# x's signs taken before the turn, the q/k bias on TensorE, one block instead of two, and transfers cut for 16 queues, in an eight-core audio tower

## The chip, the cores and the metric

The program runs on all 8 cores of one Trainium2 chip. Each core takes 8 of the 64 batch elements, with no exchange between cores. The metric is the device time in microseconds (us) of the slowest core.

## The reference, cut to what matters

x has shape (64, 250, 128). Three layers follow each other; N is 248 tokens and C 64 channels.

```python
h = (conv1d(sign(x), sign(kernel)) + bias - moving_mean) * rsqrt(moving_var + eps) + beta   # 3 taps, 128 -> 64
z = layernorm(h);  q, k, v = z @ w_qkv.T + b_qkv                                          # 8 heads of 8
a = [q.k * scale, (q.k)**2 * riem_scale, (qr(q).Q . qr(k).Q)**2 * grassman_scale]         # 24 planes
a = softmax(conv_w . batchnorm(a) + conv_b);  h = h + (a @ v) @ w_proj.T + b_proj
z2 = layernorm(h);  H = gelu(z2 @ W1 + b1);  gates = softmax(H @ Wg + bg)                 # 8 experts
h = h + gates[best] * (H @ Wd[best] + bd[best])
```

## The kernel before, in words

A core holds 8 batch elements as NP = 4 pairs. A pair has 4 token tiles of 124 rows (NT). All pairs are kept in SBUF from one end to the other. The program has two blocks, and at the end of a block every engine waits for all the others. Each engine works through its own instructions in the order in which they are written; semaphores join them.

**The first block, called the front here (lines 146 to 464).** SyncE loads x of pairs 0, 1 and 3 and then the packs of constants "weights", "halved" and "late"; ScalarE loads "urgent", "masks" and x of pair 2. One load of x has 125 partitions (XT), two tokens of 128 channels in each. Then the pairs go through a pipeline (line 193 gives the order: each step has a lag). TensorE turns x as float32 (turn_x, line 221), VectorE takes the signs out of PSUM (signs, line 419), and TensorE convolves with 12 small matmuls (line 233). VectorE scales and takes mean and variance (norms, lines 426 to 435), ScalarE takes the root, VectorE the reciprocal, and GpSimd forms z (lines 365 and 369). TensorE turns z (line 246), ScalarE and VectorE split it into a high and a low part (zh, line 310; zl, line 445), and TensorE projects to q and k (lines 258 to 260). VectorE adds the bias while it copies q and k to SBUF (keep_qk, line 452). TensorE multiplies q and k with themselves (grams, line 269), and VectorE keeps the blocks of each head (own_blocks, line 460). Beside this, ScalarE and GpSimd round the weights of the later stages and form what the rounding lost (lines 293 to 299 and 343): whi and wlo for the features, wlh, wll, y_parts and w1h for the experts. SyncE moves zh and zl into stacked rows zs (line 133), pair by pair; those of the last pair come at the beginning of the second block.

**The second block, its prologue.** TensorE gathers the blocks of all heads into one tile with 32 small matmuls (line 878). VectorE then runs the elimination that stands for the QR factors (grassmann, lines 1598 to 1694), 128 matrices beside each other, step after step, each step waiting for the one before. Between its steps VectorE forms the first four products of raw features (first_product, line 1595) when TensorE has them (lines 756 and 757). After it come the factors of the mixing (mixing and constant_shift, lines 1546 to 1571), the 32 small matmuls of line 898, the pieces of line 597, the three G features (line 762) and their products (line 1461). Then the six tiles of the first two heads are made: ScalarE scales one part into PSUM (scaled, line 969), VectorE adds the other (mixed, line 1418), ScalarE or VectorE rounds (Fh, lines 1124 and 1427), and GpSimd or VectorE forms the low part (Fl, lines 1207 and 1434). The parts alternate between two PSUM banks.

**The slots.** 4 pairs of 16 slots follow. A slot computes the scores of 124 tokens and two heads with 18 matmuls (line 809), their row maxima (line 1514), exponentials (line 1033), turns (line 824) and sums over v (line 839), and each engine also does in it the tiles of the next two heads, the features of the next pair and what ends the pair before. In slot 12 of the first pair GpSimd forms the low part of W1 (low_first_layer).

**The epilogue.** The experts run over the 16 token tiles (lines 731 and 734). SyncE stores each pair with one transfer from 124 partitions (line 681). The store of pair 2 waits for GpSimd, that of pair 3 for VectorE's last residual (line 1387).

## Time and profile before

| What | Time |
|---|---|
| Median of 3 runs | 324.97 us (324.9 to 326.21) |
| The profiled execution itself | 325.97 us |
| Its span on the slowest core, core 5 | 324.2 us |
| Spans of all cores | 322.4 to 324.2 us |
| Busy: TensorE matmul / VectorE / ScalarE / GpSimd | 272.4 / 270.9 / 207.8 / 193.1 us |
| Mean granted clock of TensorE, core 5 | 0.934 |

A row of the profile says how long an engine was busy with an instruction or a group. PE is TensorE, PEld its weight loads, DVE VectorE, ACT ScalarE, POOL GpSimd and SP SyncE; a q behind a name means the engine's queue. Matmuls overlap, so that several that follow each other take less than the sum of their durations. The granted clock (PEclk) is a share of full speed: 1.00 is 2.4 GHz and 0.50 is 1.2 GHz.

### The profile page before, as it was taken

The numbers are of one execution on the slowest core, as the hardware profiler recorded it, in microseconds if no ns is written. First come the engines' busy times: TensorE is split into PE (matmuls) and PEld (weight loads), VectorE is DVE, ScalarE is ACT, GpSimd is POOL, SyncE is SP. The second block draws the span as 40 slices with busy tenths as digits, with TensorE's granted clock in tenths as the row PEclk, the third lists the DMA queues.
The fourth block names the chain that finished last, engine by engine and source line by source line (L and its number), as shares of the span: only waits on it lengthen the run. The fifth ranks groups of instructions, "written<-read, shape, count | busy, mean of one in ns | idle before, by whom it ended". The sixth has DMA issues, their size and how long they took to land.

```text
span 324.2 us, 6560 instructions; the slowest of 8 cores (322.4 to 324.2 us)
## 1 busy us (share of the span) xinstructions
PE 272.4 (84%) x2388; PEld 251.2 (78%) x2388; DVE 270.9 (84%) x616; ACT 207.8 (64%) x422; POOL 193.1 (60%) x227
## 2 busy tenths in 40 slices
PE   0497822379999899999999989999999999999970
PEld 0396622359898798898998889889899998699960
DVE  1476889799999999998999999999999763578882
ACT  2044430658788688888687888868787768845530
POOL 6058001767945879756756794585565444358892
PEclk9999955557999999999999999999999999999996
DMA  4813100000000000000000000000000000000002
GB/s 114 238 65 80 33 1 0 2 0 2 0 2 0 2 3 0 2 1 2 2 1 2 0 2 0 3 1 3 2 0 2 0 2 2 2 2 0 2 16 47
DMA packets 6075, 5.17 MB, mean 16 GB/s; under 512 B 4404, under 2 KB 5660, under 8 KB 6044
## 3 DMA queue, kind: packets, MB, share of 16 engines
q1 hardware_dynamic: 5501, 4.17, 5.1%
q10 hardware_dynamic: 543, 0.59, 0.7%
q8 instruction: 19, 0.31, 0.4%
q14 instruction: 12, 0.10, 0.1%
HBM read 3.24 MB, written 0.51 MB: 12 GB/s over the span
## 4 chain that ended last, share of the span: by engine, by line
PE 48%; DVE 25%; issue 7%; POOL 6%; ACT 2%; DVEq 0%; POOLq 0%
PE ps L809 25%; PE ps L734 6%; PE ps L824 6%; DVE Fh L1427 5%; DVE fx L1418 4%; POOL Fl L1207 4%; PE ps L839 3%; DVE nmax L1514 2%; DVE fkh L1444 2%; PE ps L762 1%; PE ps L731 1%; DVE Fl L1434 1%; PE ps L757 1%; PE ps L756 1%; POOL mbh L597 1%
## 5 line engine op out<-in xcount | busy, mean ns | idle before, releaser
L1207 POOL TENSOR_TENSOR Fl<-fx,Fh 128x496 fp32r<-128x496 f32 x80 | 101.2, 1268 | 61.7 <-DVE Fh L1427 61.5
L809 PE MATMUL ps<-fkh,Fh 128*124 128x248 f32 x384 | 72.7, 298 | 7.6 <-ACT Fh L1124 4.6
L1418 DVE SCALAR_TENSOR_TENSOR fx<-fg,mix,ps 128x496 f32<-128x496 f32 x96 | 69.0, 720 | 1.1 <-ACT ps L969 1.0
L809 PE MATMUL ps<-fkh,Fl 128*124 128x248 f32 x384 | 66.7, 283 | 2.2 <-POOL Fl L1207 2.1
L969 ACT ACTIVATE ps<-fq,mix 128x496 f32<-128x496 f32 x96 | 65.5, 684 | 4.0 <-DVE fx L1418 3.9
L809 PE MATMUL ps<-fkl,Fh 128*124 128x248 f32 x384 | 65.9, 281 | 0.0
L809 PEld LDWEIGHTS ps<-fkh,Fh 128*124 128x124 f32 x384 | 55.0, 190 | 10.2 <-issue 4.9
L1033 ACT ACTIVATE prob<-ps,nmax 124x248 f32<-124x248 f32 x128 | 52.6, 464 | 13.5 <-DVE nmax L1514 13.3
L1427 DVE CAST Fh<-fx 128x496 fp32r<-128x496 f32 x93 | 57.7, 620 | 0.0
L809 PEld LDWEIGHTS ps<-fkh,Fl 128*124 128x124 f32 x384 | 54.0, 188 | 3.7 <-POOL Fl L1207 3.3
L809 PEld LDWEIGHTS ps<-fkl,Fh 128*124 128x124 f32 x384 | 54.2, 189 | 0.0
L1042 ACT COPY probT<-ps 124x496 f32<-124x496 f32 x62 | 35.6, 574 | 28.7 <-PE ps L824 28.4
L1514 DVE TENSOR_REDUCE nmax<-ps 124x2 f32<-124x496 f32 x64 | 42.7, 667 | 10.7 <-PE ps L809 10.6
L824 PE MATMUL ps<-masks,prob 124*124 124x124 f32 x256 | 38.4, 272 | 0.8 <-ACT probT L1042 0.8
L824 PEld LDWEIGHTS ps<-masks,prob 124*124 124x124 f32 x256 | 28.2, 139 | 7.2 <-issue 6.4
L839 PE MATMUL ps<-probT,vx 124*9 124x248 f32 x256 | 16.4, 374 | 0.4 <-DVE probT L1396 0.4
L1190 POOL TENSOR_TENSOR fg<-fg 124x256 f32<-124x256 f32 (+2 forms) x16 | 15.3, 957 | 0.6
L221 PE MATMUL ps<-masks,xt 125*128 125x125 f32 x16 | 4.3, 425 | 12.2 <-DMA masks<-in_masks 7.6
L221 PEld LDWEIGHTS ps<-masks,xt 125*128 125x128 f32 x16 | 3.0, 223 | 12.9 <-DMA masks<-in_masks 7.6
L734 PE MATMUL ps<-wlh,Fl 128*124 128x264 f32 (+1 forms) x64 | 13.0, 284 | 0.0
L734 PE MATMUL ps<-wll,Fh 128*124 128x264 f32 (+1 forms) x64 | 12.9, 283 | 0.0
L734 PE MATMUL ps<-wlh,Fh 128*124 128x264 f32 (+1 forms) x64 | 12.8, 282 | 0.0
(231 smaller groups left out, 488.6 us busy)
## 6 DMA issues: line engine op xcount, KB each, us to landing
halved<-in_halved SPq DMA_DIRECT2D x1, 936.0 KB, 12.4
xt<-in_x SPq DMA_DIRECT2D x3, 250.0 KB
late<-in_late SPq DMA_DIRECT2D x1, 644.0 KB, 13.3
zs<-zh SPq DMA_DIRECT2D x8, 62.0 KB, 2.1
zs<-zl SPq DMA_DIRECT2D x8, 62.0 KB, 2.3
out_dram<-h_all SPq DMA_DIRECT2D x4, 124.0 KB
weights<-in_weights SPq DMA_DIRECT2D x1, 256.0 KB, 13.8
xt<-in_x ACTq DMA_DIRECT2D x1, 250.0 KB
```

What stands on the lines that cost most here:

```text
L734: mm = pe.matmul(dst, hp[:, g % 2, c, at:at + NT], w_[:, c, lo:hi], start=False, stop=hp is hidh and w_ is wlh and c == 1)
L809: mm = pe.matmul(dst, F_[:, u % 2, o, ft, b * N + t * NT:b * N + (t + 1) * NT], k_[:, par, ft, b * N:(b + 1) * N], start=n == 0, stop=n == ...
L824: mm = pe.transpose(ps[0:NT, T_BANK, at:at + NT], prob[:, tb, o, mt * NT:(mt + 1) * NT], ident[0:NT, 0:NT])
L839: mm = pe.matmul(ps[SLOT * j:SLOT * j + VW, O_BANK, b * N:(b + 1) * N], vx[:, par, 2 * b + mt, OG * og + j, :], probT[:, b, mt, j, :], sta ...
L969: nc.scalar.activation(part(n), fq[:, (par + shift) % 2, ft, :], ACT.Copy, scale=mix[:, 0, ft, head:head + 1]).then_inc(part_ready, 1)
L1033: ins = nc.scalar.activation(prob[:, sp_, o, :], ps[0:NT, score_bank(S), o * N:(o + 1) * N], ACT.Exp, bias=nmax[:, sp_, o:o + 1])
L1042: nc.scalar.copy(probT[:, b, :, j:j + UH, t * NT:(t + 1) * NT], ps[0:NT, T_BANK, 0:2 * UH * NT].rearrange("p (m o n) -> p m o n", m=2, o=U ...
L1190: gp.tensor_tensor(chosen[:, k, 0:m, 0:n], chosen[:, k, 0:m, 0:n], chosen[:, k, 0:m, n:2 * n], ALU.add).then_inc(halved, 1)
L1207: gp.tensor_tensor(Fl[:, u % 2, o, ft, :], fx[:, k % 4], Fh[:, u % 2, o, ft, :].bitcast(F32), ALU.subtract).then_inc(lo_ready[True], 1)
L1418: nv.scalar_tensor_tensor(out=fx[:, k % 4], in0=fg[:, (par + shift) % 2, ft, :], scalar=mix[:, 1, ft, head:head + 1], in1=part(n), op0=ALU ...
L1427: nv.tensor_copy(Fh[:, u % 2, o, ft, :], fx[:, k % 4]).then_inc(hi_ready, 1)
L1514: nv.tensor_reduce(nmax[:, sp_], ps[0:NT, score_bank(S), 0:PW].rearrange("p (o n) -> p o n", o=UH), AX.X, ALU.max, negate=True).then_inc(n ...
```

## The change

- **Loads.** x comes as rows 0 to 111 of each pair, and one transfer brings rows 112 to 124 of all four. "urgent" is cut into "chan" and "kconv", "halved" into "wf" and "wall". SyncE's order is x0, the rest, x1, x3, weights, wf, late, wall; ScalarE's is chan, masks, kconv, x2.
- **Signs.** VectorE takes them in SBUF from float32 to bfloat16, TensorE turns bfloat16 against a bfloat16 identity, and ScalarE copies the turned signs out of PSUM (keep_x).
- **Bias.** One more matmul for each half of a pair adds the q/k bias in PSUM (ones2 by qkb), and ScalarE, instead of VectorE, copies q and k out.
- **One block.** The front becomes functions that the engines call at the beginning of their prologues, with an order written out by hand. Tiles of the second block are now allocated beside those of the first.
- **Moved into the front.** The products of Q1, Q2 and Q3, the reciprocals and factors of the mixing (some of them on GpSimd and ScalarE), the identity of the elimination, and the gather.
- **Moved behind the front.** Rounding wall, y_bias and w1: ScalarE's part during the elimination, GpSimd's low parts in slots 12 to 15 of the first pair (low_experts).
- **Matmuls whose results nobody reads.** 12 and then 2 of 512 columns at the start of the front (keep_busy), and groups of 496 columns on zeros around and during the elimination (write_zeros).
- **First tiles.** Parts 2, 3 and 4 get banks of their own, ScalarE rounds all six tiles, and the table of the exponential is loaded during the elimination.
- **Stores.** Rows 0 to 111 and 112 to 123 apart; for the last pair the second goes through ScalarE's queue.

```diff
+X_MAIN, OUT_MAIN = 112, 112
...
     "masks": (("ident", 128), ("bmask", H), ("dmask", D), ("eye8", D * D)),
-    "urgent": (("chan", 4 * C), ("kconv", TAPS * C)),
+    "chan": (("chan", 4 * C),),
+    "kconv": (("kconv", TAPS * C),),
...
+                eng.dma_start(xt[0:X_MAIN, p].rearrange("p (b t) c -> p b (t c)", b=2),
+                              x[2 * p:2 * p + 2].rearrange("b (p t) c -> p b (t c)", t=2)[0:X_MAIN]).then_inc(x_in[p], 16)
...
+                eng.dma_start(xt[X_MAIN:].rearrange("p q (b t) c -> p (q b) (t c)", b=2),
+                              x.rearrange("b (p t) c -> p b (t c)", t=2)[X_MAIN:]).then_inc(x_rest, 16)
...
+                load_x(sp, 0)
+                load_x_rest(sp)
+                for p in (1, 3):
+                    load_x(sp, p)
+                for pack in ("weights", "wf", "late", "wall"):
+                    load(sp, pack)
+                for p in range(NP):
+                    for k, ready in enumerate((zh_ready, zl_ready)):
+                        sp.wait_ge(ready, p + 1)
+                        stack_rows(sp, p, k)
...
+            def front_tensor(pe, product, gather):
+                def keep_busy(n, bank):
+                    for _ in range(n):
+                        pe.matmul(ps[:, bank, :], busy[:, 0:128], busy[:, 128:], start=True, stop=True)
...
+                    for k in range(4):
+                        mm = pe.transpose(ps[:, X_BANK + p, :].bitcast(BF16)[:, k * CIN:k * CIN + XT], sgn[:, p, k, :],
+                                          ident16[0:XT, 0:XT])
+                    mm.then_inc(xT_ready, 1)
...
+                    for b in range(2):
+                        dst = ps[0:NT, Y_BANK + p, b * 4 * C:(b + 1) * 4 * C]
+                        at = slice(b * NT, (b + 1) * NT)
+                        pe.matmul(dst, ones2[:], qkb[:], start=True, stop=False)
+                        pe.matmul(dst, zl[:, p, at], wqkh[:], start=False, stop=False)
+                        pe.matmul(dst, zh[:, p, at], wqkl[:], start=False, stop=False)
+                        mm = pe.matmul(dst, zh[:, p, at], wqkh[:], start=False, stop=True)
+                    mm.then_inc(qk_ready, 1)
...
+                pe.wait_ge(busy_ready, 1)
+                keep_busy(12, Y_BANK + NP - 1)
+                pe.wait_ge(ident_ready, 1)
+                turn_x(0)
+                keep_busy(2, Y_BANK + NP - 1)
+                conv(0)
+                turn_x(1)
+                turn_x(2)
+                conv(1)
+                turn_x(3)
+                conv(2)
+                turn_z(0)
+                conv(3)
+                project(0)
+                turn_z(1)
+                grams(0)
+                project(1)
+                pe.wait_ge(zs_in[0], 64)
+                pe.wait_ge(act_hi, HI_Q)
+                pe.wait_ge(pool_step, POOL_Q_DONE)
+                product(T_Q1)
+                turn_z(2)
+                grams(1)
+                project(2)
+                pe.wait_ge(own_ready, 1)
+                product(T_Q2)
+                turn_z(3)
+                grams(2)
+                project(3)
+                product(T_Q3)
+                grams(3)
+                gather()
...
+                def keep_x(p):
+                    act.wait_ge(xT_ready, p + 1)
+                    nc.scalar.copy(xs[:, p, :].rearrange("c (b n t) -> c b t n", b=2, t=2),
+                                   ps[:, X_BANK + p, :].bitcast(BF16)[:, 0:4 * CIN]
+                                   .rearrange("c (b t n) -> c b t n", b=2, t=2)[:, :, :, 0:XT]).then_inc(xs_ready, 1)
...
+                def keep_qk(p):
+                    act.wait_ge(qk_ready, p + 1)
+                    nc.scalar.copy(qk[:, 4 * p:4 * p + 4, :].rearrange("p t c -> p (t c)"), ps[0:NT, Y_BANK + p, :]
+                                   ).then_inc(qk_kept, 1)
...
+                for pack in ("chan", "masks", "kconv"):
+                    load(act, pack)
+                load_x(act, 2)
+                table_load()
+                channel_std()
+                keep_x(0)
+                keep_x(1)
+                keep_x(2)
+                qk_weights()
+                deviation(0)
+                keep_x(3)
+                split_z(0)
+                high_weights(Q_COLS)
+                deviation(1)
+                keep_qk(0)
+                high_weights(KV_COLS)
+                split_z(1)
+                keep_tops(0)
+                deviation(2)
+                mixing_roots()
+                keep_qk(1)
+                keep_q1()
+                split_z(2)
+                keep_tops(1)
+                deviation(3)
+                keep_qk(2)
+                split_z(3)
+                keep_tops(2)
+                keep_qk(3)
+                keep_tops(3)
...
+                norm(0)
+                norm(1)
+                pool.wait_ge(act_hi, HI_Q)
+                subtract(wlo[0:C, Q_COLS], cst["wf"][0:C, Q_COLS], whi[0:C, Q_COLS].bitcast(F32))
+                assert steps[0] == POOL_Q_DONE, steps[0]
+                norm(2)
+                scale_factors()
+                norm(3)
+                twin_factor()
+                pool.wait_ge(act_hi, HI_KV)
+                subtract(wlo[0:C, KV_COLS], cst["wf"][0:C, KV_COLS], whi[0:C, KV_COLS].bitcast(F32))
+                assert steps[0] == POOL_KV_DONE, steps[0]
...
+                def signs(p):
+                    if p == 0:
+                        dve.wait_ge(x_rest, 16)
+                    dve.wait_ge(x_in[p], 16)
+                    nv.tensor_scalar(sgn[:, p], xt[:, p], 0.0, 0.5, ALU.is_ge, ALU.subtract).then_inc(sgn_ready, 1)
...
+                nv.memset(busy[:], 1.0).then_inc(busy_ready, 1)
+                offset()
+                identity()
+                signs(0)
+                kernel_signs()
+                signs(1)
+                signs(2)
+                norms(0)
+                inverse(0)
+                signs(3)
+                low_bias()
+                norms(1)
+                inverse(1)
+                split_z(0)
+                norms(2)
+                inverse(2)
+                split_z(1)
+                own_blocks(0)
+                norms(3)
+                inverse(3)
+                split_z(2)
+                own_blocks(1)
+                place_identity()
+                split_z(3)
+                own_blocks(2)
+                product(T_Q2)
+                shift_sums()
+                own_blocks(3)
+                product(T_Q3)
+                mixing()
...
+        FIRST_BANKS = {T_Q1: 4, T_Q2: 0, T_Q3: 5, T_K1: 3, T_K3: 0, T_G1: 3, T_G2: 0, T_G3: 1}
+        FIRST_PARTS = {2: SIDE, 3: M_BANK, 4: T_BANK}
+        FIRST_FREED = {5: 2, 6: 1}
...
+            def store(eng, g, rows):
+                eng.dma_start(out[2 * g:2 * g + 2].rearrange("b (t p) c -> p (b t) c", t=2)[rows],
+                              h_all[rows, tiles(g), :]).then_inc(stored, 16)
...
-                                     h_all[:, tiles(g), :]).then_inc(stored, 16)
-                    sp.wait_ge(stored, 16 * NP)
+                        store(sp, g, slice(0, OUT_MAIN))
+                        if g < NP - 1:
+                            store(sp, g, slice(OUT_MAIN, NT))
+                    sp.wait_ge(stored, 16 * 2 * NP)
...
+                    def write_zeros(n):
+                        for _ in range(n):
+                            pe.matmul(ps[:, O_BANK, 0:PW], w1l[C:, 0, 0:128], zs[C:, 0], start=True, stop=True)
...
+                        product(T_K1)
+                        product(T_K2)
+                        product(T_K3)
+                        gather_tops()
+                        write_zeros(8)
+                        product(T_V)
+                        for d in range(4, D):
+                            pe.wait_ge(b_step, SIGNS_BEGUN + 4 * d)
+                            write_zeros(3)
+                        write_zeros(4)
+                        m_products()
+                        write_zeros(8)
+                        for k in (T_G1, T_G2, T_G3):
+                            product(k)
+                        write_zeros(8)
...
+                        for n in range(3):
                             scaled(0, n, 0)
-
-                        for n in range(FT):
-                            act.wait_ge(mixed_ready, n + 1)
-                            nc.scalar.copy(Fh[:, 0, 0, tile_of(0, n)[-1], :], fx[:, n]).then_inc(hi_ready, 1)
-                            scaled(0, n + PART_BANKS, 0)
-                        for n in range(FT + PART_BANKS, 8):
-                            scaled(0, n, 0)
+                        act.wait_ge(m_split, 4)
+                        scaled(0, 3, 0)
+                        feature(PROLOGUE.index(T_G1), T_G1, 0, 0)
+                        act.wait_ge(side_free, PROLOGUE.index(T_G1) + 1)
+                        scaled(0, 4, 0)
+                        for n in range(TILES):
+                            high(n)
+                            if n in (2, 3, 5):
+                                scaled(0, {2: 5, 3: 6, 5: 7}[n], 0)
...
+                        act.wait_ge(res_on_dve, 1)
+                        store(act, NP - 1, slice(OUT_MAIN, NT))
...
+                    def low_experts(n):
+                        if n == 0:
+                            pool.wait_ge(expert_hi, EXPERT_W1)
+                            for t in range(2):
+                                at = slice(t * C, (t + 1) * C)
+                                gp.tensor_tensor(w1l[at, t], cst["w1"][at], w1h[at].bitcast(F32), ALU.subtract
+                                                 ).then_inc(w1_low, 1)
+                                pool.wait_ge(w1_low, t + 1)
+                        elif n < 3:
+                            gp.tensor_tensor(wll[:, n - 1], wl[:, n - 1], wlh[:, n - 1].bitcast(F32), ALU.subtract
+                                             ).then_inc(wall_low, 1)
+                        else:
+                            at = slice(Y_LOW, Y_LOW + 1)
+                            pool.wait_ge(wall_low, 2)
+                            pool.wait_ge(lo_ready[True], lows(0, tile_stepped(NS - 1) - 1, True))
+                            gp.tensor_tensor(y_parts[at], cst["y_bias"][at], y_parts[at].bitcast(F32), ALU.subtract
+                                             ).then_inc(wall_low, 1)
+                            pool.wait_ge(wall_low, 3)
...
-                            low(0, n - 1, 0)
+                        for n in range(3, TILES):
+                            low(0, n, 0)
...
                         low(0, 2, 0)
                         for n in range(FT + 1, TILES + 1):
                             mixed(0, n, 0)
-                            high(0, n - 1, 0)
```

## Rows read from the trace of the kernel before

**Rows 1.** Chain of work that ended last, share of the span by engine.

```profile
PE 48%; DVE 25%; issue 7%; POOL 6%; ACT 2%; DVEq 0%; POOLq 0%
```

**Rows 2.** Stretches: length, each engine's busy us (instructions), PEclk, DMA share, GB/s.

```profile
71.00:310.00 239.00, 232.89 (x2056) 216.19 (x2056) 213.94 (x408) 180.66 (x361) 156.97 (x169) 0.99 0.01 1
```

**Rows 3.** Busy time by stretch while x and the packs land.

```profile
9.00:10.00 1.00, 0.00 (x0) 0.00 (x0) 0.49 (x1) 0.00 (x0) 0.00 (x0) 1.00 1.16 301
```

**Rows 4.** Timeline of the front: start, us, engine, line, out<-in, count, [idle before].

```profile
14.43 0.42 DVE L426 TENSOR_TENSOR h_all<-ps,aff 124x256 f32<-124x256 f32 x1 [0.18 <-PE ps L238]
15.41 0.36 DVE L435 BATCH_NORM_AGGREGATE mv<-moments 124x2 f32<-124x6 f32 x4
15.88 1.09 PE L221 MATMUL ps<-masks,xt 125*128 125x125 f32 x4 [1.49 <-DMA xt<-in_x]
22.86 0.42 DVE L426 TENSOR_TENSOR h_all<-ps,aff 124x256 f32<-124x256 f32 x1
24.10 0.41 PE L260 MATMUL ps<-wqkh,zh 128*124 128x256 f32 x1
24.12 0.38 DVE L445 TENSOR_TENSOR zl<-ps,zh 128x248 fp32r<-128x248 f32 x1
24.67 0.68 DVE L452 TENSOR_TENSOR qk<-ps,weights 124x512 f32<-124x512 f32 x1
...
25.59 0.28 PE L260 MATMUL ps<-wqkh,zh 128*124 128x256 f32 x1
```

**Rows 5.** Timeline of the front's end and the elimination's beginning.

```profile
27.59 2.42 POOL L343 TENSOR_TENSOR wll<-halved,wlh 128x1040 fp32r<-128x1040 f32 x1
30.09 1.27 POOL L343 TENSOR_TENSOR y_parts<-late,y_parts 1x520 fp32r<-1x520 f32 x1
30.59 0.29 DVE L460 TENSOR_TENSOR prod<-ps,masks 128x128 f32<-128x128 f32 x1 [0.18 <-PE ps L269]
31.87 2.09 PE L878 MATMUL ps<-masks,prod 64*64 64x8 f32 x32 [1.33 <-PEq L200]
34.06 0.22 DVE L1602 COPY gw<-ps 128x64 f32<-128x64 f32 x1 [0.67 <-PE ps L878]
36.73 0.73 DVE L1595 SCALAR_TENSOR_TENSOR fq<-ps,late,qa 128x496 f32<-128x496 f32 x1
```

**Rows 6.** Granted clock where it falls and where it rises.

```profile
39.00:40.00 1.00, 0.09 (x1) 0.00 (x0) 0.93 (x5) 0.36 (x2) 0.50 (x1) 0.50 0.00 0
77.00:78.00 1.00, 1.00 (x11) 1.00 (x10) 0.97 (x2) 0.00 (x0) 1.00 (x3) 1.00 0.00 0
```

**Rows 7.** Timeline from the last sums of the elimination to the first scores.

```profile
52.46 0.93 PEld L898 LDWEIGHTS ps<-masks,probT 64*64 64x64 f32 x16 [0.21 <-DVE probT L1694]
55.75 0.32 DVE L1704 CAST mch<-ps 128x64 fp32r<-128x64 f32 x2
57.30 0.57 PE L762 MATMUL ps<-qs,mbh 128*128 128x248 f32 x1 [3.81 <-DVE mbl L597]
61.09 1.37 DVE L1418 SCALAR_TENSOR_TENSOR fx<-fg,mix,ps 128x496 f32<-128x496 f32 x2
70.43 0.72 DVE L1418 SCALAR_TENSOR_TENSOR fx<-fg,mix,ps 128x496 f32<-128x496 f32 x1
70.58 1.24 POOL L1207 TENSOR_TENSOR Fl<-fx,Fh 128x496 fp32r<-128x496 f32 x1 [0.35 <-DVE Fh L1427]
```

**Rows 8.** Waits between 110 and 136 us.

```profile
POOL Fl L1207 <- DVE Fh L1427: 5.3, 10, 1.4
```

**Rows 9.** The end: timeline, SyncE's waits, stretch 320 to 321, and zs transfers.

```profile
318.08 1.18 SPq L681 DMA_DIRECT2D out_dram<-h_all  x2
...
SPq L669 <- DMA out_dram<-h_all: 4.5, 1, 4.5
...
320.00:321.00 1.00, 0.00 (x0) 0.00 (x0) 0.00 (x0) 0.00 (x0) 0.00 (x0) 0.50 0.27 55
...
DMA to landing us min/median/max: 2.0/2.1/3.1
```

More of the change, by code:

```diff
@@ L137, in audio_tower @@
         with ExitStack() as st:
[L138 removed]
+            for pack in ("chan", "kconv", "weights", "wf"):
                 hold(pack, st)
@@ L332, in _, with front_vector, linker @@
+            def front_vector(dve, product, place_identity, shift_sums, mixing):
+                nv = nc.vector
+                def linker(done):
                     steps = [0]
```

688 lines of the change are left out of this document (335 added, 353 removed).

## The prediction

> **What bounds the kernel now.** I read the stretches of busy time first, then the timeline of the first 80 us and of the last 8, then the waits. The span has three parts. From 71 to 310 us TensorE is busy for 232.9 of 239 us at a granted clock of 0.99 [rows 2], and it holds the largest share of the chain that ended last, 48% [rows 1]. The change hardly touches these slots. The head, up to 71 us, is a string of handovers: loads, the front, a barrier, the elimination on VectorE, the first tiles. The tail is the last store. So the change is worth what the head and the tail lose, if the slots don't give it back. I work on the profiled execution: a span of 324.2 us in a time of 325.97, which is 1.0 above the median of 324.97. The sum is a difference, and I take it off the median.
>
> **Term A, the front up to the gather.** Before, the first pair's norms begin at 14.43 [rows 4]. TensorE still waited for x of the third pair at 15.88 [rows 4], while the queues moved 301 GB/s at best [rows 3]. Now x (1.0 MB) and the three packs issued beside it (328 KB) stand ahead of everything else. At 301 GB/s that is 4.4 us; from about 2 us, with a microsecond for completion, all x is there by about 8, and x0 with its rest by about 5.5. Then follow for pair 0 its signs (I take 0.6, nearest the other passes over 500 columns), the turn, the copy by ScalarE (0.6) and the convolution (1.9 with its offset): norms begin at about 9.0. The 12 matmuls of keep_busy, 512 columns each, take 12 x 0.43 = 5.1 us at 1.2 GHz. They start when VectorE has filled their tile, at about 1.5, and end at about 6.6, where the first turn is ready, so they cost next to nothing. If the tile came a microsecond later, they would cost that microsecond.
>
> The end of the front does not follow by all of this 5.4 us, since the later pairs are held by the engines. Before, pair 3 took from 22.86 (its norms) to 30.88 (its own_blocks), 8.0 us [rows 4, 5]. I keep this latency: TensorE gains from a higher clock and pays for the bias matmuls (8 x 0.12 to 0.2 = 1.0 to 1.7 us in all). What is new is the spacing of pairs. VectorE has for each pair norms 1.35 (14.43 to 15.77), the reciprocal with its wait for the root about 0.5, signs 0.6, zl 0.38 and own_blocks 0.29, that is 3.15 us. It no longer adds the bias (0.68 [rows 4], now 0.6 on ScalarE). Shared out over four pairs it also has low_bias, the identity, the product of Q2 and the shift sums, together 2.6 us. That makes 3.8 a pair. So own_blocks of pair 3 end at 9.0 + 3 x 3.8 + 8.0 = 28.4, the 32 small matmuls take 2.1 as before [rows 5], and VectorE copies gw at about 31.0 with hand-over gaps, against 34.06 [rows 5]. The barrier (30.88 to 31.87) is gone in this. **A = 3.0 us.** The bounds are wide. VectorE's own work up to the end of the front (four pairs, and the pieces that are not theirs) is about 15.5 us from 9.0, with the gather not before 26.7, so A is at most 7.4. From the other side ScalarE is in order: deviation(2) stands behind keep_qk(0), and deviation(3) behind keep_qk(1) and keep_q1. A round is root, reciprocal, zl 0.4, project, keep_qk 0.6, keep_q1 0.7, zh 0.35, tops 0.4, about 4.8 us where TensorE runs at 1.2 GHz; that ends at 9.0 + 14.4 + 8.0 + 2.2 = 33.6, and A is 0.5. ScalarE would then also hold pair 0 for the weights pack, which stands behind x.
>
> **Term B, two products leave the elimination.** The products of Q2 and Q3 stood between its steps, 0.73 us each [rows 5], on a chain where each step waits for the one before. Q2's now lies in the front (counted in A), Q3's beside the gather, which takes 2.1 us on TensorE while VectorE does that product and the mixing (1.0). **B = 1.5 us**, between 0.8 (if the gather is there before the mixing ends) and 1.5.
>
> **Term C, mixing and shift leave the chain.** Before, VectorE worked on them until 55.75, when it turned to the M products [rows 7]. TensorE began the second half of these at 52.46 and needed about 1.1 us, so they were ready at 53.5. The wait for TensorE is what is late next. **C = 55.75 - 53.5 = 2.2 us**, and not less than 1.5 if matmuls on zeros stand ahead of the M products.
>
> **Term D, from the M products to the slots.** Call the copy of M time 0. G1 can start at 1.55 (57.30 - 55.75), and the last pieces come at 3.1. At 2.4 GHz G3 is done by about 3.75, the two G products follow one another from 3.15, and the first mixed tile starts at 4.6; before, it was 5.34 (61.09 [rows 7]). Then VectorE has four tiles of 0.73, one low part (0.7 to 1.5) and three tiles, and reaches the eighth at 11.2. Before, with rounding on it, it was there at 70.43, which is 14.7 [rows 7]: 3.5 earlier. GpSimd's low part of the sixth tile ends at about 12.8 against 16.1 (70.58 + 1.24): 3.3. Scores of slot 0 then wait for GpSimd, not for TensorE, and end at about 13.2. **D = 3.3 us**, at 2.4 GHz. The clock is what this rests on. Before, it fell to 0.50 at 39, after the gather, two groups of products and small matmuls, and came back by 77 [rows 6], after several us in which TensorE had no gap. Now 8 matmuls on zeros follow the gather of tops, and 3 stand in each of the last four steps. Matmuls of the same shape took 0.41 at 24.10 and 0.28 at 25.59 [rows 4], so that groups of zeros cost 1.8 us for 8 at the high clock (496 columns each) and 3.4 at the low one. The group before G has 1.55 us of cover. At the high clock it costs 0.25; at the low one 1.85, and the G matmuls 1.1 more. Then D is about 0.5.
>
> **Term E, the tail.** SyncE issues the stores of pairs 2 and 3 between 318.08 and 319.26 and waits for them for 4.5 us; meanwhile the queues are at 0.27 of their time and move 55 GB/s [rows 9], what four of 16 would give. Transfers of 64 rows (zs, 62 KB) land in 2.1 us [rows 9]. With 124 KB a pair spread over all queues, 3.7 us of data become about 1, and one more issue on SyncE (0.3) goes off. **E = 2.5 us**, between 0 (if the writes' own latency is what it waits for) and 2.9. The Trainium skill (DMA: Bandwidth & Descriptors, Why a DMA increments its semaphore by 16 and not by 1) says that a copy is spread over the largest number up to 16 that divides the row counts, which would be 4 for 124 rows, 5 for 125 and 16 for 112; by it E is whole. The same page (Rules for kernel authors) advises against cutting a transfer into two by partitions, since both halves go over the same queues; if that held here, E and the earlier x would be worth nothing and the time 2.5 us higher. The 0.27 speaks for the first of these rules.
>
> **Term F, what is given back.** Rounding left the front: GpSimd's 2.42 and 1.27 us [rows 5] are now in slots 13 to 15 of the first pair, beside low parts that TensorE needs at the next unit. GpSimd waited 5.3 us for VectorE's rounding from 110 to 136 [rows 8], which covers it in amount but not in place. **F = -1.0 us**, between 0 and -3.7. Without its cover it would be -3.7.
>
> **Sum.** 3.0 + 1.5 + 2.2 + 3.3 + 2.5 - 1.0 = 11.5, and 324.97 - 11.5 = **313.5 us**.
>
> **Rivals.**
> - **R1, the front is bound by ScalarE's order.** A is 0.5, the rest stands: 316.0. For it: ScalarE takes over 8 copies of 0.6 us and each root waits behind a copy of another pair. Against: 2.05 us of rounding leave it, and TensorE's projections should be faster.
> - **R2, the clock is low after the elimination all the same.** D is 0.5: 316.3; with R1, 318.8. For it: T_V waits for VectorE, and TensorE has about 3 us with nothing to do before it. Against: 12 matmuls on zeros close to one another follow.
> - **R3, the front is better than I think**, near VectorE's own work: A is 7, 309.5. For it: TensorE and the loads stop being the brake. Against: the round through ScalarE.
> - **R4, slower than before: the slots lose clock.** If all cores reach the slots with TensorE denser and earlier, and the granted clock of 71 to 310 drops, each per cent costs 2.3 us; from 5% on the change is slower (at 0.90 instead of 0.99: 313.5 + 23 = 337). Against it stands that all cores already run these slots at 0.99 to 1.00. The Trainium skill (TensorE: Matmul & The Clock Gate, Part 1) has a limiter that takes a die to 13/16 once three cores run dense matmuls; the trace before doesn't agree, as it shows none of it in 239 us.
>
> **How the numbers follow.** The forecast, 310.5 to 315.5, has 0.53; R1 0.17, R2 with or without R1 0.12, R3 0.13, R4 0.02, and no gain from the head at all 0.03. The range for 8 in 10 is 308.5 to 318.5. A measurement here can tell about 0.5% (1.6 us) from no change. Faster by more than that: 0.94; within it 0.03; slower 0.03.
>
> **What would show each step.** A: the first norms at 9 and the copy of gw at 31; R1 would show VectorE's reciprocal waiting for ScalarE's root for 2 us and more. B: no 496-column product between the elimination's steps until K2. C: VectorE waiting for TensorE ahead of the M copy, and no mixing there. D: PEclk at 1.00 from 39 to 76, and 4.6 us from the copy of M to the first mixed tile. E: SyncE's last wait near 2 us. F: waits of TensorE for Fl at slot 16. The forecast is wrong if the slots, counted from the first scores to the last row maximum, change by more than 2 us.

## The result, and the profile after

The changed kernel takes **327.32 us** (median of 7 runs, 326.51 to 327.87) against 325.0 (7 runs, 324.82 to 326.21). The ratio is 1.006, 95% interval 1.0044 to 1.0076: slower by 0.6%. The forecast was 313.5, faster, and the range ended at 318.5. Direction and size are both wrong. One execution each of act_order (346.18 us) and clock_held (347.11), in which the cores of one die show a lower granted clock than the others, is left out of their figures below.

The page after, its span and two rows of the 40 slices:

```profile
span 324.7 us, 6700 instructions; the slowest of 8 cores (322.3 to 324.7 us)
PE   6789959979899898999999989999999999899990
PEclk9655955658999999999999999999999999999998
```

The slots are as dense as before. What changed lies in the first ten slices, where the clock of this core now falls three times: between 11 and 12 us, between 41 and 42, and between 65 and 66. The same landmarks in VectorE's timelines, each a mean over the 8 cores of the profiled execution, split the time. gw is the tile on which the elimination works, the spread is the last thing that it writes (probT), and M is the tile mch that TensorE's M products give:

| us | before | after | predicted gain, gain |
|---|---|---|---|
| first norms begin | 14.08 | 10.43 | |
| from there to the copy of gw | 18.89 | 24.49 | A: 3.0, **-2.0** with the row above |
| to the last spread (elimination) | 17.92 | 16.64 | B: 1.5, 1.3 |
| to the copy of M | 3.76 | 3.04 | C: 2.2, **0.7** |
| to the first row maximum | 17.88 | 17.62 | D: 3.3, **0.3** |
| to the last row maximum (slots) | 200.70 | 204.04 | F: -1.0, **-3.3** |
| to the last residual | 43.84 | 43.76 | |
| from there to the end (core 5) | 6.06 | 3.39 | E: 2.5, 2.7 |

The last row is core 5 alone. The changes sum to +0.3 us in the profiled executions. That of before lay 1.0 above its median and that of after 0.8 below its own, which makes 2.1 of the 2.3 between the medians. The cores of after also lie further apart: its stretch from norms to gw took 23.7 to 26.1 us by core, against 18.5 to 19.6, and the slowest core counts.

**The front.** VectorE's timeline of after on core 5, cut to the rows that the argument needs, and ScalarE's beside it (start, duration, what it did, and in brackets the idle time ahead of it and what ended it):

```profile
10.43 0.42 DVE L586 TENSOR_TENSOR h_all<-ps,aff 124x256 f32<-124x256 f32 x1
12.52 0.18 DVE L601 RECIPROCAL rstd<-rstd 124x4 f32<-124x4 f32 x1 [0.76 <-ACT rstd L397]
13.92 0.43 DVE L586 TENSOR_TENSOR h_all<-ps,aff 124x256 f32<-124x256 f32 x1
16.74 0.18 DVE L601 RECIPROCAL rstd<-rstd 124x4 f32<-124x4 f32 x1 [1.48 <-ACT rstd L397]
17.14 0.41 DVE L586 TENSOR_TENSOR h_all<-ps,aff 124x256 f32<-124x256 f32 x1
21.28 0.18 DVE L601 RECIPROCAL rstd<-rstd 124x4 f32<-124x4 f32 x1 [2.81 <-ACT rstd L397]
21.87 0.41 DVE L586 TENSOR_TENSOR h_all<-ps,aff 124x256 f32<-124x256 f32 x1
26.19 0.18 DVE L601 RECIPROCAL rstd<-rstd 124x4 f32<-124x4 f32 x1 [2.99 <-ACT rstd L397]
30.47 0.42 DVE L611 TENSOR_TENSOR zl<-ps,zh 128x248 fp32r<-128x248 f32 x1 [3.29 <-ACT zh L401]
33.98 0.29 DVE L617 TENSOR_TENSOR prod<-ps,masks 128x128 f32<-128x128 f32 x1 [0.49 <-PE ps L328]
36.56 0.23 DVE L1835 COPY gw<-ps 128x64 f32<-128x64 f32 x1 [0.91 <-PE ps L1060]
...
19.45 0.59 ACT L406 COPY qk<-ps 124x512 f32<-124x512 f32 x1 [2.73 <-PE ps L318]
20.96 0.29 ACT L397 ACTIVATE rstd<-mv,ln_eps 124x4 f32<-124x4 f32 x1
23.92 0.59 ACT L406 COPY qk<-ps 124x512 f32<-124x512 f32 x1 [2.28 <-PE ps L318]
25.87 0.29 ACT L397 ACTIVATE rstd<-mv,ln_eps 124x4 f32<-124x4 f32 x1
```

The root of pair 2 (20.96) stands behind ScalarE's copy of q and k of pair 0 (19.45), which waited 2.73 us for TensorE's projection. VectorE's reciprocal waits for that root, and the norms of pair 3 (21.87) stand behind the reciprocal. One round through four engines carries one pair. This is what R1 said would show it.

**The clock and the zeros.** Stretches of after on core 5 (length, busy time of each engine with its count, granted clock, DMA share, GB/s), and TensorE's timeline around the products of M:

```profile
10.00:11.00 1.00, 0.43 (x8) 0.43 (x9) 0.88 (x3) 0.62 (x1) 0.00 (x0) 1.00 0.96 368
12.00:31.00 19.00, 16.39 (x115) 13.91 (x114) 7.64 (x40) 7.63 (x21) 9.03 (x17) 0.50 0.28 74
32.00:42.00 10.00, 9.32 (x101) 7.53 (x99) 7.81 (x39) 6.35 (x11) 0.51 (x1) 0.99 0.11 22
44.00:62.00 18.00, 16.59 (x74) 13.17 (x75) 11.86 (x54) 5.20 (x11) 4.02 (x4) 0.50 0.01 2
63.00:65.00 2.00, 1.57 (x7) 0.93 (x6) 1.96 (x4) 0.89 (x2) 0.60 (x2) 1.00 0.01 4
66.00:76.00 10.00, 8.91 (x34) 7.53 (x35) 9.13 (x12) 8.07 (x15) 9.29 (x10) 0.50 0.00 0
```

```profile
47.27 7.11 PE L1047 MATMUL ps<-zs,w1l 64*128 64x496 f32 x16 [0.31 <-DVE q L1908]
54.31 1.88 PE L1081 MATMUL ps<-masks,probT 64*64 64x8 f32 x32
56.12 3.67 PE L1047 MATMUL ps<-zs,w1l 64*128 64x496 f32 x8
59.72 0.57 PE L935 MATMUL ps<-qs,mbh 128*128 128x248 f32 x1
```

The clock fell to 0.50 between 11 and 12 us and again behind the gather. From 44 to 62 TensorE was busy for 16.59 of 18 us, and the clock stayed at 0.50. It came back at 62 to 63, when the G products were done, and was at 0.50 again from 66 to 76, after a stretch from 64.6 to 66 without a matmul. So the zeros did not bring the clock back in time for M and G. At 0.45 us each they were themselves the path. 16 of them end at 54.4, after the last spread (53.2 to 53.6), so that all 32 M products stand behind them, and 8 more hold G1 until 59.72.

**The slots and the tail.** Low parts in the waits of before (110:136 us; who waited for whom, us in total, times, longest), then in those of after (110:142 us), and SyncE's last wait in after:

```profile
PEld ps L809 <- POOL Fl L1207: 0.6, 1, 0.6
PE ps L809 <- POOL Fl L1207: 0.4, 1, 0.4
...
POOL Fl L1429 <- DVE Fh L1664: 3.6, 7, 1.4
PEld ps L982 <- POOL Fl L1429: 2.9, 3, 1.6
PE ps L982 <- POOL Fl L1429: 2.3, 3, 1.4
...
SPq L838 <- DMA out_dram<-h_all: 1.8, 1, 1.8
```

GpSimd's wait for VectorE fell from 5.3 [rows 8] to 3.6, and TensorE's wait for GpSimd grew from 0.4 to 2.3. From row maximum 12 to row maximum 20 it takes 27.7 us where it took 24.2 (mean of 8 cores), so the 3.3 us that the slots lost lie there. From 71 to 310 us the granted clock is 0.99 as before [rows 2]. SyncE waits 1.8 us where it waited 4.5 [rows 9].

### The profile page after: what moved, and what is told of

It is laid out like the page before. It is cut to its first block, busy times and chain, and to the rows that moved or that the text cites. A ratio compares the mean times of both kernels' runs of the same rounds, so it can differ in the third digit from the quotient of the medians.

```text
span 324.7 us, 6700 instructions; the slowest of 8 cores (322.3 to 324.7 us)
## 1 busy us (share of the span) xinstructions
PE 294.9 (91%) x2450; PEld 263.9 (81%) x2450; DVE 268.5 (83%) x606; ACT 215.0 (66%) x436; POOL 196.3 (60%) x235
## 4 chain that ended last, share of the span: by engine, by line
PE 53%; DVE 22%; POOL 8%; issue 8%; ACT 4%; DMA 2%; ACTq 0%; DVEq 0%; POOLq 0%
PE ps L982 23%; PE ps L905 6%; POOL Fl L1429 6%; DVE fx L1655 5%; PE ps L997 5%; DVE Fh L1664 4%; PE ps L1047 3%; PE ps L1012 3%; DMA xt<-in_x 2%; DVE nmax L1751 2%; PE ps L935 2%; DVE fkh L1681 2%; PE ps L902 1%; PE ps L930 1%; PE ps L968 1%
## 5 line engine op out<-in xcount | busy, mean ns | idle before, releaser
L1664 DVE CAST Fh<-fx 128x496 fp32r<-128x496 f32 x90 | 59.4, 660 | 0.0
L1047 PE MATMUL ps<-zs,w1l 64*128 64x496 f32 x40 | 14.9, 538 | 0.3 <-DVE q L1908 0.3
L905 PE MATMUL ps<-wlh,Fh 128*124 128x264 f32 (+1 forms) x64 | 12.9, 282 | 0.0
L905 PE MATMUL ps<-wll,Fh 128*124 128x264 f32 (+1 forms) x64 | 12.9, 282 | 0.0
L1047 PEld LDWEIGHTS ps<-zs,w1l 64*128 64x128 f32 x40 | 10.2, 267 | 3.2 <-DVE q L1908 0.9
```

The source lines that it names most:

```text
L905: mm = pe.matmul(dst, hp[:, g % 2, c, at:at + NT], w_[:, c, lo:hi], start=False, stop=hp is hidh and w_ is wlh and c == 1)
L1047: pe.matmul(ps[:, O_BANK, 0:PW], w1l[C:, 0, 0:128], zs[C:, 0], start=True, stop=True)
L1664: nv.tensor_copy(Fh[:, u % 2, o, ft, :], fx[:, k % 4]).then_inc(hi_ready, 1)
```

## The experiments

All ratios are against the kernel before, run beside them on the same chip. Its median was 324.99 us beside the first four runs, 325.83 beside the next four and 325.0 beside the last four, so that times of different groups compare only within about 0.8 us. The diffs are shortened: several lines stand in one, and "..." marks what is left out. "To gw" is the stretch from the first norms to the copy of gw, mean of 8 cores (before 18.9, after 24.5).

| run | us | ratio, 95% interval | to gw |
|---|---|---|---|
| stores_loads_alone | 319.11 | 0.981 (0.979 to 0.983) | 17.9 |
| no_zeros | 323.26 | 0.995 (0.993 to 0.997) | 24.3 |
| experts_early | 326.08 | 1.003 (1.002 to 1.004) | 24.7 |
| act_order | 324.83 | 0.998 (0.997 to 1.000) | 22.6 |
| clock_held | 321.89 | 0.990 (0.986 to 0.993) | 23.9 |
| lag_order | 323.36 | 0.992 (0.990 to 0.995) | 25.3 |
| lag_order_bias | 322.91 | 0.991 (0.988 to 0.994) | 24.3 |
| lag_bias_experts | 320.14 | 0.983 (0.980 to 0.986) | 25.1 |
| norms_ahead | 318.76 | 0.979 (0.977 to 0.982) | 20.7 |
| norms_ahead_bias | 316.82 | 0.974 (0.971 to 0.976) | 19.2 |
| norms_ahead_experts | 314.61 | 0.967 (0.964 to 0.970) | 20.0 |
| norms_ahead_filled | 313.97 | 0.965 (0.962 to 0.968) | 19.5 |

**stores_loads_alone.** On the kernel before, only the transfers of x and of the output are cut.

```diff
-                eng.dma_start(xt[:, p]..., x[2 * p:2 * p + 2]...)
+                eng.dma_start(xt[0:112, p]..., x[2 * p:2 * p + 2]...[0:112])
+                if p == 0: eng.dma_start(xt[112:]..., x...[112:])
-                        sp.dma_start(out[2 * g:2 * g + 2]..., h_all[:, tiles(g), :])
+                        for rows in (slice(0, 112), slice(112, NT)): sp.dma_start(out[...][rows], h_all[rows, tiles(g), :])
```

> The kernel before with only the transfers of the change: x as rows 0 to 111 of each pair and one transfer of the rest, and each store cut the same way, all on their old queues. In the profile of the change the stretch from VectorE's last residual to the end of the span fell from 6.06 to 3.39 us. Theory S (the stores are worth this wherever they stand): the tail falls by 2.5 to 2.7 us here too, to 3.4 to 3.6. Theory L (the loads are worth nothing, because the front is held by its hand-overs): the first norms come 2 to 4 us earlier than 14.4, but the copy of gw comes less than 1 us earlier than before. Rival to L: with x earlier the whole front moves, and gw comes 2.5 us or more earlier. Time: 322.3 by S and L, 320 by S and the rival.

319.11 us, 5.9 below before. SyncE's last wait is 1.4 us and the stretch from the last residual to the end 3.6 instead of 6.06, so the stores give 2.5. The first norms begin at 11.04 instead of 14.08, and the copy of gw comes 4.0 us earlier. So both parts pay: theory S holds, theory L (the loads are worth nothing) does not, and its rival does. All the rest of the change together costs 8.2 us. The last store shows why, core 5:

```profile
315.00:317.00 2.00, 0.00 (x0) 0.00 (x0) 0.00 (x0) 0.00 (x0) 0.00 (x0) 0.50 0.63 124
```

The queues are busy for 0.63 of their time and move 124 GB/s, where they were at 0.27 with 55 GB/s [rows 9]. The Trainium skill (DMA: Bandwidth & Descriptors) has the two rules that the prediction weighed. By Rules for kernel authors a cut by partitions gives nothing; here the two cuts gave 5.9 us. By the rule on how many engines a copy is spread over (Why a DMA increments its semaphore by 16 and not by 1), 4 engines take 124 rows, 5 take 125 and 16 take 112; the trace agrees with this one.

**no_zeros.** After, with one matmul on zeros instead of 40.

```diff
-                        write_zeros(8)
+                        write_zeros(1)
                         product(T_V)
-                        for d in range(4, D): pe.wait_ge(b_step, ...); write_zeros(3)
-                        write_zeros(4)
                         m_products()
-                        write_zeros(8)
                         for k in (T_G1, T_G2, T_G3): product(k)
-                        write_zeros(8)
```

> The changed kernel without the groups of matmuls on zeros (one is left, ahead of T_V, which clears the bank of the sums). Theory Z (they run at 1.2 GHz, stand ahead of the M products and of G, and cost): from the last spread to the copy of M 2.3 us or less (3.03 with them on every core), from the copy of M to the first mixed tile 5.4 (7.1 with them), so the first row maximum comes 1.5 to 2.5 us earlier, and the time is 325 to 326. Rival (they are what brings the clock back early, the first unit of the slots needs it): the first tiles start earlier, but scores run at 1.2 GHz for longer, from the first mixed tile to the first row maximum it takes 12.5 instead of 10.5, and the time is 327 or more.

From spread to the copy of M 1.54 us instead of 3.04, and from there to the first row maximum 15.30 instead of 17.62: 3.8 of the 4.1 us that the time fell. On core 5 the clock is at 0.50 from 41 to 71 us without them. So the rival, by which the zeros bring the clock back early and pay for themselves, falls.

**experts_early.** After, with GpSimd's low parts of the expert weights in the elimination instead of slots 12 to 15.

```diff
                         fill_unit(2, kx[:, 2, :])
+                        for n in range(4): low_experts(n)
                         pool.wait_ge(spread_ready, 2)
...
-                        if first and s >= 12: low_experts(s - 12)
```

> The changed kernel with GpSimd's low parts of wall, y_bias and W1 formed in its prologue, during the second half of the elimination, where it had nothing to do for 12 us, instead of in slots 12 to 15 of the first pair. Theory F (these four stand between low parts that TensorE waits for): row maximum 12 to row maximum 20 takes 24.2 us again (27.0 to 28.4 in the change, 24.18 before), and the time falls by 2.5 to 3.5 us to about 324.2. Rival (GpSimd's work slows VectorE's chain by as much wherever it stands): the elimination from the copy of gw to the last spread takes 1 us or more longer than 16.64, and the time falls by less than 1.5 us. A third: the 3 us in the slots come from something else (the new allocation), and row maximum 12 to 20 stays at 27.

Slots 12 to 20 take 24.9 us instead of 27.7, nearly as before (24.2). The elimination takes 20.4 instead of 16.6. So the cost moved, as the rival had it. GpSimd and VectorE in the timeline of this run:

```profile
47.74 2.54 POOL L1491 TENSOR_TENSOR wll<-oT,wlh 128x520 fp32r<-128x520 f32 x2
47.91 1.15 DVE L1901 SCALAR_TENSOR_TENSOR tmp<-q 128x1 f32<-128x1 f32 x1
48.98 0.15 DVE L1906 RECIPROCAL inv_pivot<-signed 128x1 f32<-128x1 f32 x1
49.17 1.13 DVE L1907 SCALAR_TENSOR_TENSOR q<-tmp,inv_pivot,q 128x1 f32<-128x1 f32 x1
```

and the same step of VectorE in after, where GpSimd had nothing to do:

```profile
49.55 0.16 DVE L1902 SCALAR_TENSOR_TENSOR tmp<-q 128x1 f32<-128x1 f32 x1
49.62 0.15 DVE L1907 RECIPROCAL inv_pivot<-signed 128x1 f32<-128x1 f32 x1
49.81 0.22 DVE L1908 SCALAR_TENSOR_TENSOR q<-tmp,inv_pivot,q 128x1 f32<-128x1 f32 x1
```

One element per partition takes 1.15 us beside GpSimd and 0.16 without it, while the reciprocal, with one input, stays at 0.15. The Trainium skill (SBUF — State Buffer, Who interferes with whom) has it that a VectorE instruction with two SBUF inputs and a GpSimd instruction that reads SBUF exclude each other for a whole instruction; the trace agrees.

**act_order.** After, with ScalarE's roots ahead of its copies.

```diff
-                high_weights(Q_COLS); deviation(1); keep_qk(0); high_weights(KV_COLS); split_z(1); keep_tops(0); deviation(2); ...
+                deviation(1); high_weights(Q_COLS); deviation(2); keep_qk(0); split_z(1); keep_tops(0); high_weights(KV_COLS); deviation(3); ...
```

> The changed kernel with ScalarE's order in the front alone changed: the root of pair p + 2 is taken ahead of the copy of pair p's q and k, the rounding of whi's second part and the mixing roots come later, and keep_q1 stands behind the copy of zh. Theory O (the front is a round through ScalarE's queue: root behind copy behind projection): VectorE's waits for the root, 1.5, 2.8 and 3.0 us in the change, fall below 1 us each, and the copy of gw comes 3 us or more earlier relative to the first norms (26.1 us on core 5, 24.5 in the mean of the cores). Theory K (it is TensorE at 1.2 GHz that sets the spacing, since its own work of 4.3 to 4.6 us in each 5 fills it): VectorE waits as long at other places, and gw comes less than 1 us earlier. Time 324.5 by O, 326.5 or more by K.

On core 5 VectorE's waits for the root fell to 1.1, 0.4 and 0.4 us, but to gw it is only 1.9 us less, and the time 2.5 less. That lies between the two theories: the order counts, and ScalarE's alone is not all of it.

**clock_held.** no_zeros, with 47 further matmuls that nobody reads between TensorE's steps of the front.

```diff
...
+                keep_busy(3, Y_BANK)
                 project(0)
+                keep_busy(1, X_BANK + 1)
                 turn_z(1)
+                keep_busy(2, X_BANK)
                 grams(0)
+                keep_busy(4, Y_BANK + 1)
                 project(1)
...
```

> Against no_zeros (323.26 us, 24.5 us from the first norms to the copy of gw), only matmuls whose result nobody reads are added in TensorE's gaps of the front, some 35 of 512 columns, each into a bank that nobody reads at that moment. Theory K: the front is long because TensorE's granted clock fell to 0.50 at 11.6 us, so that a pair costs TensorE 4.4 us of its 4.9; with the clock at 1.00 through the front the pairs follow one another in about 3.7 us, the copy of gw comes near 31, and the time is about 319.5. Theory O: the chain zT, zh, zl, project, qk, grams, which the order on TensorE runs one pair at a time, is the cost at any clock; then the copy of gw moves by less than 1 us and the time stays at 322.5 to 323.5.

```profile
10.00:12.00 2.00, 2.00 (x27) 1.51 (x25) 1.30 (x9) 1.31 (x2) 0.00 (x0) 1.00 1.07 316
12.00:15.00 3.00, 2.80 (x29) 1.74 (x28) 1.97 (x6) 1.64 (x5) 2.07 (x3) 1.00 0.58 205
15.00:30.00 15.00, 14.78 (x135) 10.24 (x134) 7.30 (x42) 6.32 (x18) 6.95 (x14) 1.00 0.29 62
```

These stretches of core 5 show the clock at 1.00 from 10 to 30 us. The splits (zl) follow each other in at most 3.7 us instead of 4.9, as theory K had it, and about 2 us are gained between the first and the last. But the added matmuls stand in the queue: the first split comes 0.6 us later behind the norms, and gw comes 1.0 us later behind the last one. To gw only 0.5 us is gained, and the time is 1.4 under no_zeros, between the two theories. So the clock is a part of the cost: this run leaves open where between 0.5 and 2 us, and the 4 us that theory K wanted are not there.

**lag_order, lag_order_bias, lag_bias_experts.** no_zeros with the pipeline of before on all engines; then the bias on VectorE; then the expert roundings in the front.

```diff
-                turn_x(0); keep_busy(2, ...); conv(0); turn_x(1); turn_x(2); conv(1); ...
+                pipeline(((0, turn_x), (1, conv), (3, turn_z), (4, project), (6, grams)))
-                signs(1); signs(2); norms(0); inverse(0); signs(3); ...
+                pipeline(((0, signs), (1, norms), (3, split_z), (1, inverse), (6, own_blocks)))
```

> Against no_zeros, the front's order on all engines is that of the kernel before (turn_x, conv, turn_z, project and grams of pairs at lags 0, 1, 3, 4 and 6, so that two to three pairs are under way); everything else stays: bias through TensorE, qk copied by ScalarE, the three Q products in the front. Theory O: norms to gw goes back from 24.5 to about 18.5 to 19.5 us, and the time is about 318 to 319. Theory K gives the same only if the clock stays at 1.00 by this order too; if the clock falls and the front is short all the same, K is wrong. If neither holds, norms to gw stays above 23 and the time above 322.

> As lag_order, and the q/k bias is added by VectorE again with the copy of qk (0.68 us a pair), so that TensorE's 8 bias matmuls and ScalarE's 4 copies go. Theory O, with the bias worth nothing either way: within 0.7 us of lag_order. Theory A: ScalarE's share in the round (0.6 us copies, between root and split of other pairs) and 8 bias matmuls of 0.2 to 0.4 cost 1 to 2 us; then this is 316.5 to 317.5.

> As lag_order_bias, and the roundings of the expert weights are back in the front, on ScalarE and GpSimd behind their last norms, as the kernel before has them. Theory F: rows 12 to 20 go back from 27.0 to 28.4 to 24.2 us, with 1.0 given back later in the cores at 28.4, and nothing is lost in the front, so the time is 2.5 to 3.0 us below lag_order_bias, near 314. The rival: ScalarE's 2.1 us and GpSimd's 3.7 us in the front hold the last pairs and the first K products, and 1 to 2 us of it are lost again (315 to 316).

The first missed both theories: to gw it took 25.3 us, with the clock at 0.50 from 12 to 20 us. Where signs are taken ahead of the turn, the old lags put pair p's signs behind the norms of pair p-2, and norms began 4.6 and 5.3 us apart in lag_order_bias. So this run did not test the old order, and no run has both the old order and the new front. The bias on VectorE took 1.0 us off the way to gw and 0.5 off the time. The step to lag_bias_experts brought what theory F said, -2.8 us, with slots 12 to 20 at 24.3, though 0.7 us of it was lost in the front. In norms_ahead_experts (100:129 us, core 5), which has the roundings in the same place, GpSimd's wait is that of before [rows 8], and TensorE's wait for GpSimd is nearly back at its 0.4:

```profile
POOL Fl L1427 <- DVE Fh L1652: 5.3, 10, 1.4
PEld ps L990 <- POOL Fl L1427: 1.0, 2, 0.6
PE ps L990 <- POOL Fl L1427: 0.6, 2, 0.4
```

**norms_ahead, norms_ahead_bias, norms_ahead_experts, norms_ahead_filled.** Against no_zeros: signs and turns run ahead, norms of a pair no longer stand behind the round of another; then the same three steps as above, the last being 21 matmuls in TensorE's gaps.

```diff
 # TensorE, behind the turns and convolutions
+                turn_z(1); project(0); turn_z(2); project(1); turn_z(3); project(2); grams(0); project(3); grams(1)
+                product(T_Q1); grams(2); product(T_Q2); product(T_Q3); grams(3); gather() ...
 # ScalarE
+                deviation(0); keep_x(3); deviation(1); high_weights(Q_COLS); split_z(0); deviation(2); ...
+                split_z(1); deviation(3); keep_qk(0); split_z(2); keep_qk(1); split_z(3); ...
 # VectorE
+                norms(0); inverse(0); signs(3); norms(1); inverse(1); low_bias(); norms(2); split_z(0); inverse(2)
+                norms(3); split_z(1); inverse(3); split_z(2); split_z(3); own_blocks(0); ...
```

> In lag_order pair p's signs stood behind the norms of pair p-2, so that norms began 4.6 and 5.3 us apart (11.96, 16.53, 21.80); that run did not test the order of before. Here, against no_zeros, the signs and turns of x run ahead as in after, and the norms of pair p+1 no longer stand behind a split or a reciprocal that waits for pair p: root, reciprocal, norms, then splits, then projections of the pairs one behind the other, then grams. Bias through TensorE and ScalarE's copies stay. Theory O (lockstep of one pair per round): norms start about 2.4 to 3 us apart, the copy of gw comes at about 31 and the time is 318.5 to 319.5. If the copies of qk on ScalarE and the bias matmuls are what counts, it comes at 33 or later and the time is above 321.

> norms_ahead with the q/k bias added by VectorE in its copy of qk. lag_order_bias stood 0.5 us under lag_order; theory: again 0.3 to 0.8 us better than norms_ahead. The rival: ScalarE waits in both for TensorE, and VectorE, which now carries 0.68 us more for each pair, becomes the brake: 0.5 to 1 us worse.

> norms_ahead_bias with the expert roundings back in the front. lag_bias_experts stood 2.8 us under lag_order_bias, with rows 12 to 20 at 24.3 us. Theory: the same 2.5 to 3 us here, so about 315 to 316. The rival: with a front that is 4 us shorter, ScalarE's 2.1 us and GpSimd's 3.7 us stand on the path (the K products wait for the low parts of wf), and 1 to 2 us of it are lost.

> norms_ahead_experts with 21 more matmuls that nobody reads in TensorE's gaps up to the projections. In clock_held the clock stayed at 1.00 in the whole front, and splits followed one another in 3.7 instead of 4.9 us, but fillers on TensorE's queue and a slower start gave most of it back. Theory K2: with the norms ahead TensorE is the engine of the round, at 0.50 it needs 2.5 us a pair for projections and turns, and keeping the clock brings another 1 to 2 us. The rival: TensorE is dense enough without them from the first projection on (it was at 1.00 and busy 5.0 of 5 us from 10 to 25 in stores_loads_alone), and the fillers bring nothing or cost up to 0.5.

The order alone takes 3.6 us out of the way to gw and 4.5 off the time (0.2 more lies in the start and 0.5 behind the copy of M). The clock is not held fixed by it: from 20 to 25 us it is 0.77 to 1.00 by core, against 0.50 to 0.83 in no_zeros. The bias back on VectorE takes 1.5 and 1.9, more than was expected. The expert roundings cost 0.8 in the front and give 2.9 in the slots. The fillers hold the clock at 1.00 from 10 to 25 us on all cores and bring 0.5 to gw, but the norms begin 0.35 later, so gw comes 0.2 earlier; the time falls by 0.6, where theory K2 wanted 1 to 2. VectorE's timeline of norms_ahead_experts:

```profile
10.07 0.42 DVE L589 TENSOR_TENSOR h_all<-ps,aff 124x256 f32<-124x256 f32 x1
12.86 0.41 DVE L589 TENSOR_TENSOR h_all<-ps,aff 124x256 f32<-124x256 f32 x1
15.13 0.43 DVE L589 TENSOR_TENSOR h_all<-ps,aff 124x256 f32<-124x256 f32 x1 [0.39 <-PE ps L289]
16.84 0.18 DVE L604 RECIPROCAL rstd<-rstd 124x4 f32<-124x4 f32 x1
17.04 0.42 DVE L589 TENSOR_TENSOR h_all<-ps,aff 124x256 f32<-124x256 f32 x1
19.96 0.42 DVE L608 TENSOR_TENSOR zl<-ps,zh 128x248 fp32r<-128x248 f32 x1 [0.46 <-ACT zh L398]
26.97 0.27 DVE L622 TENSOR_TENSOR prod<-ps,masks 128x128 f32<-128x128 f32 x1
30.22 0.23 DVE L1823 COPY gw<-ps 128x64 f32<-128x64 f32 x1
```

Norms are 1.9 to 2.8 us apart, the fourth at 17.04 instead of 21.87, and the waits of 3 us for ScalarE are gone. The last version beats both kernels: 313.97 us, 3.5% under before and 13.4 us under the change as it was made. Its front is still not shorter than the old one with the new loads: gw comes at 30.2 us, against 28.9 in stores_loads_alone (32.97 before). What it gains on that run lies behind gw, in the elimination and up to the first row maximum. No run shows what the signs in SBUF or the single block are worth by themselves.

## Why the prediction was wrong

**A is the step that failed.** Three spacings of 3.8 us, 11.4 in all, are what core 5 shows in sum (10.43, 13.92, 17.14, 21.87: 11.44), but by luck: the step took them from VectorE's own work, and they were 3.5, 3.2 and 4.7, with VectorE waiting 1.5 and 2.8 us for ScalarE's roots. Two other numbers were wrong. The norms began at 10.43 and not at 9.0: all of x was to be there by about 8, but the signs of pair 2, which stand ahead of the first norms, waited for x until 10.09, and the kernel's signs for kconv until 8.02. And pair 3 took 12.4 us from its norms to its own blocks (21.87 to 34.27), where the step kept the 8.0 of before. With 1.4 and 4.4 the forecast of gw, 31.0, becomes 36.8; it came at 36.56. This is the slowest core; on seven others gw follows the last norms by 12.9 us instead of 14.7, and with them the mean of gw is 34.9. Those 8.0 us were not the latency of a pair but the state of the queues behind it: before, the norms ran ahead and projections followed each other closely. The hand-written order lets one pair through per round, and the last pair finds a round of pair 2 still ahead of it. The step also counted on a higher clock for TensorE; the clock was 1.00 in the front before and 0.50 here. R1 named the mechanism and its 4.8 us a round (measured 4.5 and 4.9), but kept the same 8.0 and so ended at 316.0; it was given 0.17. Of the 5.6 us by which the way to gw grew, norms_ahead takes back 3.6 by the order, with the clock that came back earlier by it, and norms_ahead_bias 1.5 by the bias, which the step had counted in at about nothing against a saving on VectorE.

**B was right** in size (1.3 for 1.5), and **E** (2.7 for 2.5): SyncE's wait fell from 4.5 [rows 9] to 1.8, and stores_loads_alone has it by itself.

**C and D were right in mechanism, and the zeros took them back.** Without the zeros the copy of M follows the spread by 1.54, a gain of 2.2 as forecast, and D is 2.6 to 3.0 for 3.3, on core 5 of no_zeros at a clock of 0.50. So D did not rest on the clock, as the step says of itself: without the zeros only 0.2 us of it lies ahead of the first mixed tile, and the rest in the tiles behind it, which VectorE no longer rounds. The step had a fair price for 8 zeros at the low clock (3.4 us, measured 3.67), though not from its rows, which both lie at a granted clock of 1.00. It knew that the clock had fallen there before [rows 6], and chose the high clock all the same. Its bound for D, 0.5, is what came (0.3); that of C, not less than 1.5, did not allow for 16 zeros in front of the products of M. R2 was this case for D, at 0.12, but it blamed the clock alone.

**F was sized wrong**: -3.3 for -1.0, inside the bounds. R4, a lower clock in the slots, did not come. GpSimd had idle time in sum (5.3 us), but in 10 pieces of at most 1.4 us [rows 8], and the three subtractions took 1.62, 1.48 and 1.30 us in slots 13 to 15, 4.4 for the 3.7 that was counted.

**The sum.** Against the forecast, A is 5.0 us worse, C 1.5, D 3.0, F 2.3, B and E nothing between them; with the 2.0 that the medians add to the profiled executions that is 13.8, which is the miss. No single miss turned the sign: the largest takes 5.0 of the 11.5 us that were forecast. The bad ends of A, B, C, D and F with E as forecast would have given 322.9, so the range ended too early, and A (-2.0) and C (0.7) lay below their own lower bounds.

## What to carry to other kernels

A latency read from a trace holds only for the order in which it was read. When an order is rewritten, walk one round through every in-order engine, and ask what each root, reciprocal or copy stands behind. A matmul that only keeps an engine busy costs its own time whenever real work stands behind it; price it at the low clock, and put it only where the wait is longer than that.

## What the runs showed of the hardware

All on core 5: the granted clock was 0.50 from 44 to 62 us in after with TensorE busy for 16.59 of 18, 1.00 from 63 to 65 and 0.50 from 66 to 76. In stores_loads_alone it stayed at 1.00 from 10 to 25 us with TensorE busy for 15.00 of 15, and in norms_ahead_filled it was at 1.00 from 10 to 30 with 18.20 of 20. VectorE's smallest instructions with two inputs in SBUF grow from 0.16 to 1.15 us beside one GpSimd subtraction, and the elimination with GpSimd's five subtractions in it took 3.8 us longer. Stores cut into 112 and 12 rows kept the queues busy for 0.63 of the time instead of 0.27. Why the bias costs 1.5 us, and which half of it (8 matmuls, or ScalarE's four copies), was not taken apart.
